# Splitting the second half's first layer and the second layer of a routed feed-forward block into three fp32r products, with full-height bias and score tiles

## What was changed

The first layer of the second 512 tokens and the whole second layer become three fp32r products in place of one fp32 product. Their operands are cut in two parts: ScalarE copies the rounded high part (`w1_high`, `mixed_high`, `w2_high`, `hidden_high`), GpSimd subtracts it for the low part (`w1_low`, `mixed_low`, `w2_low`, `hidden_low`). The last chunk, half empty, puts two of its three products into one. b2 enters as high and low rows of the last chunk. The masked hidden tile `hm` has one buffer for both halves instead of two. The bias row of the attention product grows from 33 to 65 rows (the last a zero), the scores' product from 64 to 128 rows. The small constants come by GpSimd's DMA queue; x is waited for tile by tile; the warm-up has 19 matmuls, not 13. The order of the work on all engines is changed. What the diff cuts here is declarations and the layout of the constants.

```diff
 SPLIT_ROWS = 65
-ROW_PARTS = 33
-WARM = 13
+ROW_PARTS = 65
+WARM = 19
...
+        hm = sb("hm", [P, NJ, GT])
+        hm_hi = [sb(f"hm_hi{g}", [P, NJ, GT], F32R) for g in range(GROUPS)]
+        hm_lo = [sb(f"hm_lo{g}", [P, NJ, GT], F32R) for g in range(GROUPS)]
...
+        W1_PARTS = [slice(LAST * P, NJ * P), slice(0, 2 * P), slice(2 * P, 4 * P)]
+        def w1_part(j):
+            return 1 if j == LAST else 2 if j < 2 else 3
...
             for p in range(PAIRS):
-                sp.dma_start(x_sb[:, 2 * p, :], x_dram[p][:, 0, :]).then_inc(x_in[p], 16)
-            sp.wait_ge(x_in[2], 32)
+                sp.dma_start(x_sb[:, 2 * p, :], x_dram[p][:, 0, :]).then_inc(x_in[2 * p], 16)
+            sp.wait_ge(x_in[5], 16)
             sp.dma_start(w1_sb[:, :, :], w1).then_inc(w1_in, 16)
             sp.dma_start(late_sb[:, 0:HEAD], late[:, 0:HEAD]).then_inc(route_in, 16)
             sp.dma_start(attn_w_sb[:, :, :], attn_w).then_inc(attn_w_in, 16)
-            sp.dma_start(late_sb[:, HEAD:], late[:, HEAD:B2]).then_inc(late_in, 16)
-            sp.dma_start(w2_sb[DM:RK, LAST, :], late[DM:RK, B2:B2 + D]).then_inc(w2_in, 16)
-            sp.dma_start(w2_sb[0:DM, LAST, :], w2[0:DM, LAST, :]).then_inc(w2_in, 16)
-            sp.dma_start(w2_sb[:, 0:LAST, :], w2[:, 0:LAST, :]).then_inc(w2_in, 16)
+            sp.dma_start(late_sb[:, HEAD:], late[:, HEAD:]).then_inc(late_in, 16)
+            sp.dma_start(w2_sb[:, :, :], w2).then_inc(w2_in, 16)
...
+            def w1_low(i):
+                pool.wait_ge(w1_hi_ready, i + 1)
+                cols = W1_PARTS[i]
+                nc.gpsimd.tensor_tensor(w1_lo[:, :, cols], w1_sb[:, :, cols], w1_hi[:, :, cols].bitcast(F32),
+                                        ALU.subtract).then_inc(w1_lo_ready, 1)
+            def mixed_low(c):
+                pool.wait_ge(xm_hi_ready, c + 1)
+                nc.gpsimd.tensor_tensor(xm_lo[:, c, :], xm[:, c, GT:2 * GT], xm_hi[:, c, :].bitcast(F32),
+                                        ALU.subtract).then_inc(xm_lo_ready, 1)
+            def hidden_low(m):
+                g, j = ORDER[m]
+                r = DM if j == LAST else P
+                pool.wait_ge(hm_hi_ready, m + 1)
+                nc.gpsimd.tensor_tensor(hm_lo[g][0:r, j, :], hm[0:r, j, :], hm_hi[g][0:r, j, :].bitcast(F32),
+                                        ALU.subtract).then_inc(hm_lo_ready, 1)
+            def w2_low():
+                pool.wait_ge(w2_hi_ready, 1)
+                nc.gpsimd.tensor_tensor(w2_lo[:, :, :], w2_sb[:, 0:LAST, :], w2_hi[:, 0:LAST, :].bitcast(F32),
+                                        ALU.subtract).then_inc(w2_lo_ready, 1)
...
+            pool.dma_start(early_sb[:, :], early).then_inc(early_in, 16)
             pool.wait_ge(half_made, 1)
             x_pow(0)
+            normalise_odd(0)
             x_pow(1)
-            normalise_odd(0)
+            x_pow(2)
             normalise_odd(1)
-            x_pow(2)
+            normalise_odd(2)
             x_pow(3)
-            normalise_odd(2)
             normalise_odd(3)
             normalise_last()
+            w1_low(0)
+            w1_low(1)
+            w1_low(2)
+            mixed_low(0)
+            mixed_low(1)
+            w2_low()
+            hidden_low(0)
+            hidden_low(1)
+            hidden_low(2)
+            hidden_low(3)
+            hidden_low(4)
             head_pow()
+            hidden_low(5)
+            hidden_low(6)
             z_pow(0)
+            hidden_low(7)
+            hidden_low(8)
+            hidden_low(9)
             z_pow(1)
             z_pow(2)
             z_pow(3)
...
+            def w1_high(i):
+                if i == 0:
+                    act.wait_ge(w1_in, 16)
+                cols = W1_PARTS[i]
+                nc.scalar.activation(w1_hi[:, :, cols], w1_sb[:, :, cols], ACT.Copy).then_inc(w1_hi_ready, 1)
+            def w2_high():
+                act.wait_ge(w2_in, 16)
+                nc.scalar.activation(w2_hi[:, 0:LAST, :], w2_sb[:, 0:LAST, :], ACT.Copy)
+                nc.scalar.activation(w2_hi[0:DM, LAST, :], w2_sb[0:DM, LAST, :], ACT.Copy)
+                nc.scalar.activation(w2_last[:, :], w2_sb[:, LAST, :], ACT.Copy).then_inc(w2_hi_ready, 1)
+            def mixed_high(c):
+                act.wait_ge(xm_ready, DC * 2 + c + 1)
+                nc.scalar.activation(xm_hi[:, c, :], xm[:, c, GT:2 * GT], ACT.Copy).then_inc(xm_hi_ready, 1)
+            def hidden_high(m):
+                g, j = ORDER[m]
+                r = DM if j == LAST else P
+                act.wait_ge(masked, m + 1)
+                if j == LAST:
+                    nc.scalar.activation(hm_lo[g][DM:P, j, :], hm[0:DM, j, :], ACT.Copy)
+                nc.scalar.activation(hm_hi[g][0:r, j, :], hm[0:r, j, :], ACT.Copy).then_inc(hm_hi_ready, 1)
...
-                    act.dma_start(x_sb[:, 2 * p + 1, :], x_dram[p][:, 1, :]).then_inc(x_in[p], 16)
-                    if p == 0:
-                        act.dma_start(early_sb[:, :], early).then_inc(early_in, 16)
+                    act.dma_start(x_sb[:, 2 * p + 1, :], x_dram[p][:, 1, :]).then_inc(x_in[2 * p + 1], 16)
...
             normalise_even(0)
             normalise_even(1)
+            transposed(0)
             normalise_even(2)
-            transposed(0)
             center(0, 0, 1)
             center(0, 1, 1)
+            w1_high(0)
             transposed(1)
             center(1, 0, 1)
             center(1, 1, 1)
+            w1_high(1)
             transposed(2)
-            token_rows()
+            w1_high(2)
             transposed(3)
             center(2, 0, 2)
+            token_rows()
+            center(2, 1, 2)
+            attention_high(0)
             router(0)
-            center(2, 1, 2)
             gram_lower()
-            attention_high(0)
+            mixed_high(0)
             bias(0)
+            w2_high()
             bias(1)
+            mixed_high(1)
             choices(0)
             bias(2)
-            attention_high(1)
+            bias(3)
             copy_queries_values()
-            bias(3)
+            hidden_high(0)
+            router(1)
+            query_products()
             bias(4)
-            query_products()
-            router(1)
-            turned_map()
+            bias(5)
+            hidden_high(1)
+            hidden_high(2)
+            hidden_high(3)
+            hidden_high(4)
             choices(1)
-            bias(5)
             bias(6)
             bias(7)
+            attention_high(1)
             bias(8)
             bias(9)
+            hidden_high(5)
+            turned_map()
+            hidden_high(6)
+            hidden_high(7)
             output_matrix()
+            hidden_high(8)
+            hidden_high(9)
...
-            def x_statistics(p):
-                dve.wait_ge(x_in[p], 32)
-                for t in (2 * p, 2 * p + 1):
-                    last = nc.vector.bn_stats(x_stats[:, t, :], x_sb[:, t, :])
-                after["x", p] = done(last)
+            def x_statistics(t):
+                dve.wait_ge(x_in[t], 16)
...
-                nc.vector.tensor_copy(row_ones[:, :], part_rows[0:ROW_PARTS, :].to_broadcast([ROW_PARTS, P]))
+                link(nc.vector.tensor_copy(row_ones[:, :], part_rows[0:ROW_PARTS, :].to_broadcast([ROW_PARTS, P])))
+                nc.vector.memset(row_ones[ROW_PARTS - 1:ROW_PARTS, :].bitcast(F32), 0.0)
...
-                nc.vector.tensor_scalar(hm[DM:RK, g, LAST, :], chosen[DM:RK, g, :], feature_rank[DM:RK, LAST:NJ],
+                nc.vector.tensor_scalar(hm_hi[g][DM:P, LAST, :], chosen[DM:P, g, :], feature_rank[DM:P, LAST:NJ],
                                         None, ALU.is_equal).then_inc(path_rows_ready, 1)
...
                                         None, ALU.is_equal).then_inc(path_rows_ready, 1)
+            def path_biases():
+                dve.wait_ge(route_in, 16)
+                hi, lo = slice(DM, RK), slice(RL, RL + E)
+                dve.wait_ge(rows_cleared, 1)
+                for r in (hi, lo):
+                    last = nc.vector.tensor_copy(w2_hi[r, LAST, :], b2[r, :])
+                link(last)
+                nc.vector.tensor_tensor(w2_hi[lo, LAST, :], b2[lo, :], w2_hi[lo, LAST, :].bitcast(F32),
+                                        ALU.subtract).then_inc(path_bias_ready, 1)
+            def w2_last_low():
+                dve.wait_ge(w2_hi_ready, 1)
+                nc.vector.tensor_tensor(w2_last[DM:P, :], w2_sb[DM:P, LAST, :], w2_last[DM:P, :].bitcast(F32),
+                                        ALU.subtract).then_inc(w2_last_ready, 1)
...
-                nc.vector.scalar_tensor_tensor(hm[0:r, g, j, :], chosen[0:r, g, :], feature_rank[0:r, j:j + 1],
+                if g == 1:
+                    dve.wait_ge(hm_lo_ready, m - NJ + 1)
+                nc.vector.scalar_tensor_tensor(hm[0:r, j, :], chosen[0:r, g, :], feature_rank[0:r, j:j + 1],
```

(180 more changed lines are left out.)

## The computation

```python
def _layernorm(x, eps=1e-5):
    return (x - mean(x)) / sqrt(var(x) + eps)

def attn(x, Wqkv_w, Wqkv_b, gn_w, gn_b, out_w, out_b):      # H = 32 heads of 8, no softmax
    q, k, v = split(x @ Wqkv_w.T + Wqkv_b)
    a = jnp.einsum('bthd,bshd->bhts', q, k)
    ctx = jnp.einsum('bhts,bshd->bthd', a, v)
    gh = (ctx - mean over (tokens, head)) * rsqrt(var + EPS) * gn_w + gn_b    # group norm per head
    return gh @ out_w.T + out_b

def ffn(x, mix_kernel, W1, b1, W2, b2, Wo1, bo1, Wo2, bo2, gamma, beta):      # P = 9 paths, DM = 64
    x_mixed = mix_kernel[0]*x[s-1] + mix_kernel[1]*x[s] + mix_kernel[2]*x[s+1]
    h = jnp.einsum('bsd,pdm->bspm', x_mixed, W1) + b1
    stacked_paths = jnp.einsum('bspm,pmd->bspd', h, W2) + b2
    scores = jnp.tanh(x_mixed @ Wo1 + bo1) @ Wo2 + bo2
    collapsed = stacked_paths[argmax(scores)]               # one path per token
    return _layernorm(x + collapsed) * gamma + beta

xn = _layernorm(x)                                          # x: (8, 1024, 256) float32
out = x + attn(xn, ...) + ffn(xn, ...)
```

## Baseline

| what | value |
|---|---|
| measured time, median of 3 (lowest, highest) | 81.87 us (80.75, 81.93) |
| profiled execution: its own time; span of its slowest core (core 3) | 81.88 us; 80.1 us |
| spans of the 8 cores | 76.4 to 80.1 us |
| granted TensorE clock, mean, of core 3 / of the shortest core (7) | 0.955 / 0.999 |
| busy on core 3: PE, DVE, ACT, POOL | 73.1, 47.8, 22.7, 9.7 us |
| granted clock on core 3 in 10 to 16 us | 0.60 |
| second layer on PE (L888) | 17.7 us busy in 80 records |
| first layer on PE (L849): 256 tokens wide; 512 wide | 9.7 us in 40; 9.2 us in 20 |
| scores on PE (L862), 64 rows high | 0.98 us for each of two calls, in the chain |
| DVE for a pair of tiles at the end: L648 sum; L652 statistics x2; L660 x2; L662; L665 x2; L675 x2; L683 sum | 0.69; 0.84; 0.33; 0.17; 0.96; 0.96; 0.69 us |
| ACT copy with cast, 128x1024 (L352) | 1.056 us |

### Its profile

One profiled execution on the slowest core, in us unless ns is written; L12 is line 12 of the kernel. 1 busy time (PEld: TensorE's weight loads), 2 busy tenths in 40 slices (PEclk: granted clock), 3 DMA queues, 4 the chain that ended last, 5 costly groups with the idle time before them and its releaser, 6 DMA issues.

```text
span 80.1 us, 1030 instructions; the slowest of 8 cores (76.4 to 80.1 us)
## 1 busy us (share of the span) xinstructions
PE 73.1 (91%) x340; PEld 55.1 (69%) x340; DVE 47.8 (60%) x150; ACT 22.7 (28%) x38; POOL 9.7 (12%) x18
## 2 busy tenths in 40 slices
PE   4990599999999999999999999999999999999960
PEld 1320499899888746885855468768888888787740
DVE  1143860458185994497235756188999399683460
ACT  0420446172759495243317440002000000000000
POOL 0030698000000000000000002004001212030000
PEclk9999555799999999999999999999999999999999
DMA  1954299999700000000000000000000000003343
GB/s 18 264 167 113 38 303 251 235 274 297 278 10 8 0 0 0 0 0 0 0 0 0 0 8 0 0 0 0 0 0 0 0 0 0 0 28 112 131 164 102
DMA packets 3223, 5.61 MB, mean 70 GB/s; under 512 B 457, under 2 KB 2706, under 8 KB 3090
## 3 DMA queue, kind: packets, MB, share of 16 engines
q1 hardware_dynamic: 2498, 4.94, 21.3%
q10 hardware_dynamic: 720, 0.60, 2.6%
HBM read 4.49 MB, written 1.05 MB: 69 GB/s over the span
## 4 chain that ended last, share of the span: by engine, by line
PE 85%; DMA 7%; DVE 2%; ACTq 1%; ACT 1%; issue 0%; DVEq 0%
PE ps_bank L849 22%; PE ps_bank L888 22%; PE ps_bank L827 10%; PE ps_bank L790 9%; DMA x_sb<-x 7%; PE ps_bank L938 4%; PE ps_bank L906 3%; PE ps_bank L815 3%; PE ps_bank L862 2%; PE ps_bank L797 2%; PE ps_bank L1000 1%; PE ps_bank L954 1%; PE ps_bank L949 1%; PE ps_bank L964 1%; PE ps_bank L923 1%; DVE x_stats L454 1%
## 5 line engine op out<-in xcount | busy, mean ns | idle before, releaser
L849 PE MATMUL ps_bank<-xm,w_sb 128*128 128x256 f32 (+1 forms) x60 | 18.8, 454 | 0.0
L888 PE MATMUL ps_bank<-w_sb,hm 128*128 128x256 f32 (+1 forms) x80 | 17.7, 380 | 0.0
L888 PEld LDWEIGHTS ps_bank<-w_sb,hm 128*128 128x128 f32 (+1 forms) x80 | 15.1, 190 | 2.1
L849 PEld LDWEIGHTS ps_bank<-xm,w_sb 128*128 128x128 f32 x60 | 10.8, 190 | 4.7 <-issue 3.8
L827 PE MATMUL ps_bank<-xn 128*128 128x257 f32 (+1 forms) x32 | 8.3, 426 | 3.1 <-ACT xn L315 3.1
L827 PEld LDWEIGHTS ps_bank<-xn 128*128 128x128 f32 x32 | 7.0, 259 | 4.6 <-ACT xn L315 3.6
L528 DVE SCALAR_TENSOR_TENSOR hm<-chosen,late_sb,ps_bank 128x512 f32<-128x512 bf16 (+1 forms) x10 | 7.1, 739 | 1.6 <-ACT ps_bank L347 1.6
L347 ACT ACTIVATE ps_bank<-ps_bank,early_sb 128x512 f32<-128x512 f32 (+1 forms) x10 | 6.4, 652 | 4.2 <-PE ps_bank L849 4.1
L454 DVE BATCH_NORM_STATS2 x_stats<-x_sb 128x6 f32<-128x256 f32 x8 | 3.0, 416 | 4.9 <-DMA x_sb<-x 4.9
L289 POOL TENSOR_TENSOR z_rstd<-z_var,minus_half 128x2 f32<-128x2 f32 x4 | 3.4, 855 | 20.2 <-DVE z_var L662 20.2
L1007 PE MATMUL ps_bank<-warm 128*128 128x512 bf16 x13 | 4.7, 534 | 1.2 <-DVE warm L694 1.2
(11 more groups left out here) (109 smaller groups left out, 92.9 us busy)
## 6 DMA issues: line engine op xcount, KB each, us to landing
attn_w_sb<-attn_w SPq DMA_DIRECT2D x1, 1280.0 KB, 9.6
late_sb<-late SPq DMA_DIRECT2D x1, 768.0 KB, 11.9
out<-x_sb SPq DMA_DIRECT2D x3, 256.0 KB, 2.3
w_sb<-w SPq DMA_DIRECT2D x1, 640.0 KB, 4.7
x_sb<-x ACTq DMA_DIRECT2D x4, 128.0 KB, 5.7
x_sb<-x SPq DMA_DIRECT2D x4, 128.0 KB, 3.7
w_sb<-w SPq DMA_DIRECT2D x1, 512.0 KB
out<-x_sb SPq DMA_DIRECT2D x2, 128.0 KB, 1.7
```

The costliest lines, as they stand in the source:

```text
L849: last = mm(ps_h[n][:, toks], w1_sb[:, c, chunk(j)], xm[:, c, GT * g + PT * first:GT * g + PT * (first + pairs)], start=(c == 0), stop=(c ...
L888: last = mm(ps, hm[0:r, g, j, toks], w2_sb[0:r, j, :], start=(j == 0), stop=(j == LAST))
```

## Expected

The prediction took TensorE, busy 73.1 of 80.1 us, to bound the kernel until another engine takes over. Gains of about 11.5 us and 3 us given back made 81.9 - 11.5 + 3 = 73.4, stated as 73.0 us, range 70.0 to 76.5.

## Measured

The kernel now needs 0.8% more time.

The changed kernel took 82.83 us against 81.87, ratio 1.008 with the 95% interval 1.005 to 1.012: slower by 0.8%, where a gain of 8.9 us was forecast. In some runs the cores of one die show a lower granted clock and take longer; medians take in all runs and ratios only those without it, so a ratio need not be the quotient of two medians.

The account below looks back on a forecast made before the run.

Parts of the forecast that it names:

- gives back 1 to 2 us for them: Last chunk's chain (first pair's layer norm, mask, cast, GpSimd subtraction) should hold the third pair up by 1 to 2 us.
- An fp32r product of three costs less than an fp32 one: TensorE: second layer 1.6 us a tile for 2.2, eight tiles, -4.7; first layer 1.3 for 1.72, five chunks, -2.
- The 0.5 us forecast for the scores: TensorE, scores' product: a gain of 0.5 us.
- The bias row at full height gives 3.2 us: Attention product on TensorE: the 33-row tile costs about 0.4 us beyond an even pace; eight at full height, -3.2 us.
- The start gains 1 us from the longer warm-up and from x tile by tile: Start: the clock fell to 0.60 in 10 to 16 us after an idle stretch; part of that is regained, -1 us.
- The subtractions fit ahead of the first pair's second layer: Masked path: ten GpSimd subtractions about 1.1 us each and ten ScalarE casts of some 0.6 fit before that layer.
- The third pair is held up 1 to 2 us: Second layer: the last chunk's chain of layer norm, mask, cast and subtraction delays the third pair by 1 to 2 us.
- VectorE sets the end for another 1 to 2: End: VectorE, 4.6 us for a pair of tiles, is slower than TensorE's 3.2 and costs another 1 to 2 us.
- the sum forecast for this stretch (4.7 + 3.2 - 3): Second layer to end: 4.7 us from its products, 3.2 from the bias row, less 3 given back.
- the second layer's term: Second layer on TensorE: 14 x 0.113 = 1.6 us a tile for 2.2, eight tiles, -4.7 us.
- The strongest way to a slower kernel: ScalarE waits for w1 ahead of the second transposes, GpSimd's subtractions cost twice the price; about 84 us, slower at 0.02.

## Looking back

### Why the prediction was wrong: the products were priced, the instructions beside them were not

The forecast was 73.0 us; the changed kernel took 82.83 us against 81.87. The main cause is that TensorE, which got faster as forecast, stood still for two new waits ahead of the second layer: 4.4 us in the profiled core (1.4 to 4.4 by core) for the last normalised tile, and 2.8 us for the first mask. Each was taken away by itself. With one VectorE step, the copy of the b2 rows, moved behind what feeds TensorE, the kernel took 0.959 of the time before, where the changed kernel takes 1.008. With the order of the changed kernel and GpSimd's subtractions cut to a few columns (the low parts are then left out of the result) it took 0.960, and 0.969 when only three of them were cut, those for the second half's tokens and the second layer's weights. With the b2 rows late, all subtractions cut and the masks first it took 0.890 or 73.04 us. That this is the forecast's number is in part luck: the forecast is for whole subtractions and gives back 1 to 2 us for them. No version that leaves nothing out came near it; the best was the one with the b2 rows late.

1. *An fp32r product of three costs less than an fp32 one: 4.7 us in the second layer, 2 in the first.* Right in mechanism, a little high in size. A tile of the second layer took 1.65 us (1.6 forecast, 2.16 before), which is 4.1 us for eight; a chunk of the first layer 1.4 us (1.3 forecast, 1.72 before), 1.6 us for five. TensorE was 9.5 us less busy without the longer warm-up; some of that is the clock, which stood at 1.2 GHz for 3.4 us in this core and for 6.8 before. The 0.5 us forecast for the scores did not come: the two calls took 0.95 and 1.03 us at full height, 0.98 each before.

2. *The bias row at full height gives 3.2 us.* Right in mechanism and nearly in size: alone in the kernel before it gave 0.967, or 2.7 us, and a tile fell from 1.21 to 0.82 us. The Trainium skill, page TensorEngine Tiling (Array Packing), section Key Properties, says that a change of the tiling mode drains TensorE. The trace agrees if a 33-row product among full-height ones is such a change, which no run here shows by itself: the product started 0.21 us after its neighbour and the next 0.31 us after it, where with 65 rows all starts are 0.12 us apart.

3. *The start gains 1 us from the longer warm-up and from x tile by tile.* This step failed, by an instruction that the prediction did not weigh at all. `path_biases`, the copy of the b2 rows, needs constants whose transfer landed at 15.0 us, and the change put it in VectorE's list in front of the last x offset, whose statistics were ready at 11.4. VectorE works in order, so the offset, two normalised tiles on GpSimd and the last Gram and transpose products stood behind a transfer that they do not need. The Gram product that waited for them began at 18.7 us. Moving one line gave back 4.9% of the time, 4.0 us. The gain itself was real: the first layer began at 17.3 us before the change (median of the cores), at 18.6 after it and at 15.2 with that line moved, 2 us earlier for the 1 us forecast. The longer warm-up did keep the clock up at first; in five of eight cores the lower clock came behind the new wait instead.

4. *The subtractions fit ahead of the first pair's second layer.* This step failed too. By their own length they do fit: 1.28 us for 512 columns where 1.1 was taken, and GpSimd was busy for 33.8 of 80.6 us. What failed is that their cost was looked for on GpSimd alone. Some VectorE instructions that began under one of them were held until it ended: the right mix 1.80 us for 0.75, the weights' low part 1.49 for 0.42, the row of ones 2.26 for 0.22. That is 4.2 us in VectorE's list ahead of the first mask, and TensorE waited 2.8 us for that mask. With only the three subtractions cut for which nobody waits, all three instructions fell to their own lengths and the 2.8 us to nothing; the ratio went from 1.008 to 0.969. The masks, which read one input from PSUM, kept 0.73 to 0.75 us throughout. The Trainium skill, page GPSIMD Engine Reference, section Key points, says that GpSimd shares its SBUF interfaces with VectorE and contends with instructions that have two SBUF inputs or run in a 2-port mode. The trace agrees for the mix and the low part, which have two; the row of ones has one, and no row shows its mode.

5. *The third pair is held up 1 to 2 us, and VectorE sets the end for another 1 to 2.* About right: TensorE waited 0.9 us for the third pair's low parts, and the chain of waits leaves TensorE for VectorE at 73.3 us, 7.3 us before the end. From the second layer's start to the end 27.6 us passed for 32.5 before. That 4.9 us gain equals the sum forecast for this stretch (4.7 + 3.2 - 3), partly by chance, since the second layer's term was 0.6 us high. All that is missing was lost before.

6. *The strongest way to a slower kernel was a wait for w1 on ScalarE and subtractions at twice the price.* ScalarE did wait 1.2 us for w1, but TensorE did not wait for it, and the price was 1.28 us. The slower time came by other ways.

Taken as a sum, the two causes explain 4.0 us (b2 rows) and 4.0 us (all subtractions cut) of the 9.7 us between the changed kernel and the one with the b2 rows late, the masks first and the subtractions cut. The last 1.7 us go with the masks moved ahead and the clock, whose mean was 0.987 or more in every profiled core there; which of the two, no run separates. The masks ahead of the other work are no cure by themselves: with the b2 rows late and whole subtractions they gave 0.984, against 0.959 without, as a two-column instruction was then held for 2.47 us and the second layer waited 1.3 and 2.0 us.

### What to carry to other kernels

When work moves to GpSimd because it has time to spare, price it on VectorE as well: look for instructions with two SBUF inputs, and for copies within SBUF, that may begin under it, and add the rest of the long instruction to each. For each instruction put at a new place in an in-order list, ask what the ones behind it feed and when the data it waits for lands; one that needs a late transfer goes behind everything that feeds the bounding engine. The sum over the bounding engine is only a floor until the lists of the others have been walked with their new waits.

### What the runs showed of the hardware

- A VectorE instruction that begins under a GpSimd subtraction may last until it ends, whatever its own size: 2.47 us for one of two columns that takes 0.15, under two subtractions in a row. Held were instructions with two inputs from SBUF and the 65x128 copy of the row of ones; never held, in any core, were the masks, with one input from PSUM (0.73 to 0.75 us), and the statistics of 256 columns (0.41 to 0.43 us).
- It works the other way too: GpSimd's 128x256 normalisation took 1.27 us beside VectorE's mixes, for 0.56 alone, its two-column power 1.61 us for 0.69, and its subtraction of 1024 columns 3.71 us for 2.53 beside VectorE's of 1024, which kept its 1.21 us (core 0 of the kernel with the b2 rows late).
- A bias product of 33 rows among full-height ones costs 0.39 us a tile more than one of 65 rows.
- In the changed kernel the clock fell to 1.2 GHz for 3.4 us at the end of TensorE's first long wait or within 1.4 us behind it in five of eight cores (waits of 2.2 to 4.4 us), and so with the second (2.8 us) in six. Where no wait was longer than 1.2 us no core fell before TensorE's last product.
